# A decoder layer on 8 cores: rows B and C spread by TensorE products, expert weights loaded earlier, a new order on every engine

## The chip, the cores and the metric

One Trainium2 chip, all 8 NeuronCores, one launch. Each core has TensorE (PE), VectorE (DVE), ScalarE (ACT), GpSimd (POOL) and SyncE (SP, which only issues DMAs here), and 16 DMA engines. The metric is the device time of the slowest core in microseconds. The cores exchange nothing: core 2b + s computes the second (s = 1) or the first half of the rows of batch b.

## What is computed

A layer of three parts, each followed by a layer norm over x + part(x), on x of 4 x 256 x 256:

```
q, k = l2n(x @ Wq) / 4, l2n(x @ Wk);  v = silu(x @ Wv);  beta = sigmoid(x @ Wb)      16 heads of 16
S_t = S_(t-1) + k_t (beta_t (v_t - S_(t-1)' k_t))';   o_t = S_t' q_t                   delta rule, 256 steps
x = layernorm(x + (o * rsqrt(mean(o o) + eps) * o_norm) @ Wo)

xc = causal_conv4(ctx @ in_proj');  u = silu(xc + conv_b)                              256 channels
dt_lo, B, C = split(x_proj @ u, 8, 16, 16);  delta = softplus(dt_proj @ dt_lo + dt_b)
h_t[e, n] = h_(t-1)[e, n] exp(delta[e, t] A[e, n]) + delta[e, t] u[e, t] B[n, t]        16 states n
x = layernorm(x + (sum_n h_t[e, n] C[n, t] + D u) * silu(x))

x = layernorm(x + x + shared experts(x) + sum of 4 of 16 experts(x), gated)            256 -> 176 -> 256 each
```

## The kernel before

Every operation has a name (`plan.op(engine, name, which, us, after, takes, frees)`), an expected duration and what it waits for. `Plan.play` runs through these once at build time and fixes each engine's order and which of seven PSUM banks a result takes; bank 7 is for fillers, products of zeros (`keep_awake`) that stand ahead of some operations by the table `FILL`. Nothing is moved afterwards: every engine takes its list in order and waits on semaphores.

*Delta rule.* The 256 steps are 16 chunks (c) of 16. `P0` to `P3` (L598) make the products of keys and queries for four chunks each; VectorE masks them into `at_g` (L1141) and ScalarE copies the rest out (L884, `s_kc`). `solve0` to `solve2` on VectorE (L1070 to L1097) invert a triangular 16 x 16 matrix per head and chunk; ScalarE spreads the result into `tile_t` (the tile tile_k, L862). `UW0` to `UW3` (L663) give the chunk's vectors, of which the W half is masked into `tile_w` (L1147); `GQ0` to `GQ3` (L598 with L672) give the matrices that `top0` to `top3` (L1158) put into `steps`. Then the recurrence: `mv` c (L906) copies the state out of PSUM, `S` c (L609) makes the next one; `O` q makes the outputs, and `osq`, `osum`, `ors`, `on`, `wo`, `ln` norm and project one half of them (j = 0, 1). `times` (L890) and `wos` (L895) are masked copies on ScalarE.

*State space part.* Eight iterations i of two states: `decay` i on ScalarE (L856), `dbu` i = delta u B (L444; 0 to 3 on GpSimd, 4 to 7 on VectorE), `scan` i on VectorE (L1044, in place in one of four buffers), `add` i = h C (L1050), `sum` i on TensorE (L582, onto `ysum`). Ahead of them stand `rows` (x_proj @ u on TensorE, L564, and three copies on ScalarE), `dt` (TensorE L572, eight ScalarE operations L839 to L845, then three GpSimd ones L504 to L506 and du at L508).

B and C are 16 rows each of one element per time step, and `dbu` and `add` need each row on all 128 partitions. SP writes `rows` to DRAM (`keep_rows`, L462) and reads it back with a partition broadcast in four parts (`spread_rows`, L468 and L469). The expert weights w1 (three parts, 3.2 MB) stand behind the first loads on SP's queue; b1, b2 and w2 (3.2 MB) behind mv12 (`load_weights`, L473 to L477).

*Last part.* `yT` and `x3T` transpose, `score` and `gates` choose experts, and `hid` j (L745), `gated` j (VectorE), `turn` g (L756, ACT L961) and `out` g (L767) are the experts' products.

The step that sets the order, and the semaphore that the weights wait for:

```
            k = min(open_, key=lambda k: (ways[k][0], -way[k] - AHEAD[stage(k[1])]))
            def load_weights():
                sp.wait_ge(s_mv, 13)
```

## Time and profile before

| | |
|---|---|
| median of 3 runs | 141.72 us (141.26 to 142.17) |
| the profiled execution | 141.84 us, span 139.5 us on core 6, its slowest core |
| spans of the eight cores | 137.4 to 139.5 us |
| busy: PE, PEld, DVE, ACT, POOL | 109.0, 72.1, 84.0, 50.5, 19.8 us |
| DMA | 14.24 MB, of it 13.86 MB read from HBM |

PE is TensorE's products, PEld its weight loads (they overlap the products). A busy PE is not PE at its peak, and here 27.1 us of its time are fillers. Times below are microseconds from the span's start on core 6. A product of fp32 operands stands in the trace as two matmul records, one of bf16 operands as one.

### The profile page before, as it was taken

What the parts mean: (1) busy time and instruction counts of PE and PEld (TensorE: products, weight loads), DVE (VectorE), ACT (ScalarE), POOL (GpSimd) and SP (SyncE); (2) the same over time, 40 slices, a digit from 0 to 9 for tenths busy, and PEclk for the clock granted to TensorE, in tenths of its full rate; (3) what the DMA queues carried; (4) which work ended last, traced back from release to release, by engine and by line L of the source; (5) the groups of instructions that cost most, each with busy time, mean ns of one, the idle gap of its engine ahead of it and who ended that gap; (6) DMA issues with size and microseconds to landing.
All of it is one profiled execution on the core that took longest, in us unless ns stands there. A gap on an engine that the chain in (4) does not pass through costs nothing. (4 is left out here: it accounts for less than half of the span.)

```text
span 139.5 us, 3726 instructions; the slowest of 8 cores (137.4 to 139.5 us)
## 1 busy us (share of the span) xinstructions
PE 109.0 (78%) x1593; PEld 72.1 (52%) x1596; DVE 84.0 (60%) x162; ACT 50.5 (36%) x106; POOL 19.8 (14%) x19
## 2 busy tenths in 40 slices
PE   6489991999925925498996897529999998999950
PEld 2076561744404615366665763427444567788730
DVE  0035634389993596987999679984521877253021
ACT  3001896499935813065257503204001013011400
POOL 0000000000079999100000000030002000000001
PEclk9977999999996595555555559995999999999998
DMA  2999993000849860000000698998100000000001
GB/s 53 243 277 306 309 350 127 5 16 9 145 131 252 262 111 5 5 0 5 5 5 5 120 211 195 265 289 276 60 0 0 5 2 0 0 0 0 0 0 38
DMA packets 8650, 14.24 MB, mean 102 GB/s; under 512 B 641, under 2 KB 6331, under 8 KB 8507
## 3 DMA queue, kind: packets, MB, share of 16 engines
q1 hardware_dynamic: 8203, 13.64, 36.3%
q10 hardware_dynamic: 432, 0.38, 0.9%
q8 instruction: 12, 0.20, 0.6%
q14 instruction: 3, 0.02, 0.1%
HBM read 13.86 MB, written 0.16 MB: 101 GB/s over the span
## 5 line engine op out<-in xcount | busy, mean ns | idle before, releaser
L592 PE MATMUL bank<-zeros 128*128 128x512 bf16 x110 | 27.1, 400 | 1.4 <-DVE zeros L1248 1.2
L1044 DVE TENSOR_TENSOR_SCAN hst_all<-decay,hst_all 128x1024 f32<-128x1024 f32 x8 | 20.4, 2544 | 1.3 <-POOL hst_all L444 1.2
L592 PEld LDWEIGHTS bank<-zeros 128*128 128x128 bf16 x113 | 11.2, 101 | 14.6 <-issue 2.3
L856 ACT ACTIVATE decay<-delta,neg_a 128x255 f32<-128x255 f32 x32 | 13.6, 495 | 6.2 <-DVE hst_all L1044 4.7
L582 PE MATMUL bank<-hst_all,const 128*128 128x256 f32 x32 | 13.4, 576 | 2.8 <-DVE hst_all L1050 2.8
L745 PE MATMUL bank<-w,x3T 128*128 128x352 f32 x36 | 11.8, 464 | 0.0
L609 PE MATMUL bank<-mv,steps 64*32 64x16 f32 x496 | 9.7, 212 | 2.6 <-ACT mv L906 2.1
L514 POOL TENSOR_SCALAR ln_r<-ln_mv 128x1 f32<-128x1 f32 (+1 forms) x3 | 0.7, 222 | 77.4 <-DVEq L1007 41.3
L767 PE MATMUL bank<-w,hst_all 128*128 128x256 f32 (+1 forms) x50 | 11.6, 381 | 0.1
L582 PEld LDWEIGHTS bank<-hst_all,const 128*128 128x128 f32 x32 | 8.7, 290 | 5.3 <-DVE hst_all L1050 3.6
L444 POOL TENSOR_TENSOR hst_all<-du,bc_b 128x1024 f32<-128x1024 f32 x4 | 11.3, 2853 | 0.1
L609 PEld LDWEIGHTS bank<-mv,steps 64*32 64x32 f32 x496 | 8.1, 146 | 5.9 <-issue 2.9
L767 PEld LDWEIGHTS bank<-w,hst_all 128*128 128x128 f32 (+1 forms) x50 | 9.4, 190 | 2.1 <-ACT hst_all L961 0.4
L626 PE MATMUL bank<-early 128*128 128x256 f32 x32 | 8.6, 416 | 2.2 <-DMA early<-in_xk 2.2
L906 ACT ACTIVATE mv<-bank 128x64 f32<-128x64 f32 x16 | 3.5, 219 | 16.0 <-PE bank L609 12.5
L961 ACT ACTIVATE hst_all<-bank 128x512 f32<-128x512 f32 (+1 forms) x7 | 3.9, 551 | 14.5 <-PE bank L756 14.3
L626 PEld LDWEIGHTS bank<-early 128*128 128x128 f32 x32 | 6.2, 200 | 5.1 <-DMA early<-in_xk 3.1
L598 PE MATMUL bank<-vkp,tile_w 32*32 32x32 f32 x256 | 4.8, 237 | 4.4 <-issue 4.4
L1236 DVE TENSOR_TENSOR bc_b<-bank,early 128x352 f32<-128x352 f32 x9 | 4.7, 523 | 5.6 <-PE bank L745 5.0
L1158 DVE SCALAR_TENSOR_TENSOR steps<-bank,const,steps 128x256 f32<-128x256 f32 x16 | 6.6, 475 | 2.4 <-PE bank L598 2.4
L598 PEld LDWEIGHTS bank<-vkp,tile_w 32*32 32x32 f32 x256 | 4.1, 149 | 7.2 <-issue 7.2
L745 PEld LDWEIGHTS bank<-w,x3T 128*128 128x128 f32 x36 | 6.4, 190 | 2.6
(136 smaller groups left out, 140.7 us busy)
## 6 DMA issues: line engine op xcount, KB each, us to landing
w<-in_w SPq DMA_DIRECT2D x3, 1056.0 KB, 16.5
bc_b<-scr_x SPq DMA_DIRECT2D x4, 512.0 KB, 10.6
w<-in_w SPq DMA_DIRECT2D x1, 1664.0 KB, 18.4
early<-in_b SPq DMA_DIRECT2D x1, 1584.0 KB, 11.9
w<-in_w SPq DMA_DIRECT2D x1, 1536.0 KB, 22.2
bc_c<-scr_x SPq DMA_DIRECT2D x4, 256.0 KB, 11.7
early<-in_qvb SPq DMA_DIRECT2D x1, 768.0 KB, 10.0
late<-in_late SPq DMA_DIRECT2D x1, 528.0 KB, 10.9
```

The costliest lines, as they stand in the source:

```text
L444: return engine.tensor_tensor(h, du[:, :, :].unsqueeze(1).broadcast_to([P, NS, 2, L]), bc_b[:, NS * i:NS * i + NS, :].unsqueeze(2).broadca ...
L582: mm = pe.matmul(o[:, 0:2 * OWN].rearrange("p (e t) -> p e t", e=2), ident, hst[i % NH][:, n, :, L - OWN:L], start=(i == 0 and n == 0), st ...
L592: pe.matmul(bank[IDLE_BANK][:, 0:IDLE_N], zeros[:, 0:P], zeros[:, :], start=True, stop=True)
L598: mm = pe.matmul(o[to:to + TP, at], stationary[r].rearrange("p g n -> p (g n)"), moving[r], start=start, stop=True, skip_group_check=True)
L609: mm = pe.matmul(out_at(half, odd, slice(to, to + TP)), steps[r, odd, place(half, c), kind, :, :].rearrange("p g n -> p (g n)"), mv[r, 2 * ...
L626: mm = pe.matmul(to, w, xT[:, kt, :], start=(kt == 0), stop=(kt == KT - 1))
L745: mm = pe.matmul(o[:, 0:FB], x3T[:, kt, :], w1[:, kt, FB * j:FB * j + FB], start=(kt == 0), stop=(kt == KT - 1))
L767: pe.matmul(o[:, 0:D], hT[r, f, :], w2[r, f, :], start=(f == 0), stop=False)
L856: act.activation(decay[i % 2][:, n, e, 1:L], delta[:, e, 1:L], ACT.Exp, scale=neg_a[:, e, NS * i + n:NS * i + n + 1]).then_inc(s_decay, 1)
L1044: dve.tensor_tensor_scan(h, flat(decay[i % 2][:, :, :, :]), h, 0.0, ALU.mult, ALU.add).then_inc(s_scan, 1)
L1158: note(dve.scalar_tensor_tensor(out=to, in0=o, scalar=state_mask[:, HT * odd + g:HT * odd + g + 1], in1=to, op0=ALU.mult, op1=ALU.add))
L1236: link(dve.tensor_tensor(h, take(key)[:, 0:FB], b1[:, FB * j:FB * j + FB], ALU.add))
```

## The change

B and C no longer pass through DRAM. `rows` makes them on TensorE at three places of the partitions (0, 32 and 64, C behind B in the free direction, 128 columns); ScalarE copies them out and rounds them to bf16 (`part1`), GpSimd subtracts (`rest` 0), ScalarE rounds the remainder (`part2`, two copies), GpSimd subtracts again (`rest` 1). The tile `parts` then holds three bf16 numbers whose sum is the fp32 one. `spread` n on TensorE multiplies them with a column of ones and zeros that is broadcast over 128 columns, so that row n stands on all partitions, and `spread` n on ScalarE copies it into `bc`. `dbu` and `add` wait for two of these (`s_bc`).

On SP's queue all first loads stand in the order of their use, and only a third of w1 behind them; the rest of w1 waits for `s_kc` = 4 (ScalarE's copies of P0 to P3), with all of w2 behind it. b1 and b2 stay behind mv12. Wb is loaded unrepeated and spread by a GpSimd copy. The `UW` masks move from VectorE to ScalarE. decay waits for delta alone. The planner's durations and its rule of choice change, a table `LATER` shifts 17 operations, and six fillers come ahead of spread 8, while those of UW0 go from 38 to 16.

```
-SSM = ("decay", "dbu", "scan", "add", "sum", "bc")
-AHEAD = {"ssm": 0.0, "else": 20.0}
+W_ENGINE = "act"
+LOADS = dict(xk=5.4, wq=.9, const=.5, ctx=.9, wvb=1.0, rest=1.0, late=2.5)
 POOL_DBU = range(0, 4)
+LATER = {
+    ("act", "UW3", 0): -1.5, ("act", "decay", 5): 1, ("act", "mv1", 0): -4, ("act", "neg_a", 0): 1, ("act", "part2", 0): -1,
...
-FILL = {("k", 0): 9, ("P0", 0): 8, ("dt", 0): 8, ("UW0", 0): 38, ("wo1", 0): 9, ("yT", 0): 26, ("x3T", 0): 12, ("score", 0): 3}
+FILL = {("k", 0): 9, ("P0", 0): 8, ("dt", 0): 8, ("spread", 8): 6, ("UW0", 0): 16, ("wo1", 0): 9, ("yT", 0): 26, ("x3T", 0): 12, ("score", 0): 3}
...
+        rows = sb("rows", [P, BC])
+        rest = sb("rest", [P, BC])
+        parts = sb("parts", [P, BC], BF16)
+        part = sb("part", [P, BC], BF16)
+        sel = sb("sel", [P, DS], BF16)
...
-        bc_b = sb("bc_b", [P, DS, L])
-        bc_c = sb("bc_c", [P, DS, OWN])
+        bc = sb("bc", [P, DS, BC])
+        bc_b, bc_c = bc[:, :, 0:L], bc[:, :, L:BC]
...
@@ -449,39 +469,32 @@
         @block.sync
         def _(sp):
             sp.dma_start(xk[:, :, :], xk_d.rearrange("(k p) n -> p k n", p=P)).then_inc(s_xk, 16)
-            sp.dma_start(const[:, :], const_d).then_inc(s_const, 16)
-            sp.dma_start(qvb[:, :, :], qvb_d.rearrange("(k p) n -> p k n", p=P)).then_inc(s_qvb, 16)
+            sp.dma_start(wq[:, :, :], wq_d.rearrange("(k p) n -> p k n", p=P)).then_inc(s_wq, 16)
+            sp.dma_start(const[:, 0:C_ALL - P], const_d[:, 0:C_ALL - P]).then_inc(s_const, 16)
+            sp.dma_start(cx[:, :], ctx_d).then_inc(s_ctx, 16)
+            sp.dma_start(wvb[:, :, :], wvb_d.rearrange("(k p) n -> p k n", p=P)).then_inc(s_wvb, 16)
+            sp.dma_start(xproj[:, :, :], xproj_d.rearrange("(e p) k -> p e k", p=P)).then_inc(s_xproj, 16)
+            sp.dma_start(dtproj[RTD:RTD + DR, :], dtproj_d).then_inc(s_dtproj, 16)
+            sp.dma_start(const[:, C_ALL - P:C_ALL], const_d[:, C_ALL - P:C_ALL]).then_inc(s_ident, 16)
             sp.dma_start(router[:, :], router_d).then_inc(s_router, 16)
             sp.dma_start(late[:, :, :], late_d.rearrange("(k p) n -> p k n", p=P)).then_inc(s_late, 16)
             for j in range(3):
+                if j == 1:
+                    sp.wait_ge(s_kc, NQ)
                 c_ = slice(FB * W1_PARTS * j, FB * W1_PARTS * (j + 1))
                 sp.dma_start(w1[:, :, c_], w1_d.rearrange("(k p) n -> p k n", p=P)[:, :, c_]).then_inc(s_w1[j], 16)
 
-            def keep_rows():
-                sp.wait_ge(s_rows, 2)
-                sp.dma_start(scr_x, rows[:, :]).then_inc(s_kept, 16)
-
-            def spread_rows(j):
-                if j == 0:
-                    sp.wait_ge(s_kept, 16)
-                n = BCS * j
-                sp.dma_start(bc_b[:, n:n + BCS, :], scr_x[n:n + BCS, :].partition_broadcast(P)).then_inc(s_bc_b[j], 16)
-                sp.dma_start(bc_c[:, n:n + BCS, :], scr_x[DS + n:DS + n + BCS, L - OWN:L].partition_broadcast(P)).then_inc(s_bc_c[j], 16)
+            for j in range(2):
+                f_ = slice(W2_PARTS * j, min(FT, W2_PARTS * (j + 1)))
+                sp.dma_start(w2[:, f_, :], w2_d.rearrange("(f p) n -> p f n", p=P)[:, f_, :]).then_inc(s_w2[j], 16)
 
             def load_weights():
                 sp.wait_ge(s_mv, 13)
                 sp.dma_start(b1[:, :], b1_d.partition_broadcast(P)).then_inc(s_b1, 16)
                 sp.dma_start(b2[:, :], b2_d).then_inc(s_b2, 16)
-                for j in range(2):
-                    f_ = slice(W2_PARTS * j, min(FT, W2_PARTS * (j + 1)))
-                    sp.dma_start(w2[:, f_, :], w2_d.rearrange("(f p) n -> p f n", p=P)[:, f_, :]).then_inc(s_w2[j], 16)
 
             for name, which in order["sp"]:
-                if name == "rows":
-                    keep_rows()
-                elif name == "bc":
-                    spread_rows(which)
-                elif name == "weights":
+                if name == "weights":
                     load_weights()
                 elif name == "give":
...
+            def remainder(last):
+
+                at = slice(64, ROWS) if last else slice(0, ROWS)
+                pool.wait_ge(s_parts, 3 if last else 1)
+                if last:
+                    pool.tensor_tensor(parts[at, :], rest[at, :], part[at, :], ALU.subtract).then_inc(s_split, 1)
+                else:
+                    pool.tensor_tensor(rest[at, :], rows[at, :], parts[at, :], ALU.subtract).then_inc(s_split, 1)
+                pool.wait_ge(s_split, 2 if last else 1)
+
+            def step_inputs():
+
                 pool.wait_ge(s_u, 1)
                 pool.tensor_tensor(du[:, :, :], delta[:, :, :], u[:, :, :], ALU.mult).then_inc(s_du, 1)
 
...
             link(pool.memset(half_power[:, :], -0.5))
+            pool.wait_ge(s_const, 16)
+            pool.tensor_copy(sel[:, :], col("sel")).then_inc(s_sel, 1)
+            pool.wait_ge(s_wvb, 16)
+            pool.tensor_copy(wb.rearrange("p k (h n) -> p k h n", n=DH),
+                             wvb[:, :, D:D + H].unsqueeze(3).broadcast_to([P, KT, H, DH])).then_inc(s_wb, 1)
             for name, which in order["pool"]:
...
                 for e in range(2):
-                    mm = pe.matmul(o[0:RTD + DR, 0:L], xproj[:, e, :], u[:, e, :], start=(e == 0), stop=(e == 1))
+                    pe.matmul(o[0:RTD + DR, 0:L], xproj[:, e, 0:RTD + DR], u[:, e, :], start=(e == 0), stop=(e == 1))
+                for e in range(2):
+                    mm = pe.matmul(o[0:ROWS, L:BC], xproj[:, e, RTD + DR:RTD + DR + ROWS], u[:, e, L - OWN:L], start=(e == 0), stop=(e == 1))
...
+            def spread(n):
+
+                o = fill(f"bc{n}")
+                if n == 0:
+                    pe.wait_ge(s_sel, 1)
+                    pe.wait_ge(s_parts, 2)
+                    pe.wait_ge(s_split, 2)
+                filled(f"bc{n}", pe.matmul(o[:, 0:BC], sel[0:ROWS, n:n + 1].broadcast_to([ROWS, P]), parts[0:ROWS, :], start=True, stop=True))
+
...
                     spread(tile_t, mn(at_g[:, :]), s_tile_t)
+                if name[:2] == "UW":
+                    q = int(name[2])
+                    o = mn(take(f"R{q}")[:, 4 * CQ * DH:6 * CQ * DH])
+                    for g in range(HT):
+                        act.activation(tile_w[:, 2 * CQ * q:2 * CQ * q + 2 * CQ, g, :], o, ACT.Copy,
+                                       scale=head_minus[:, g:g + 1]).then_inc(s_tile_w, 1)
                 if name[:2] == "mv":
...
                     act.activation(dtlo[RTD:RTD + DR, :], o[RTD:RTD + DR, 0:L], ACT.Copy).then_inc(s_dtlo, 1)
-                    act.activation(rows[:, 0:L - OWN], o[0:2 * DS, 0:L - OWN], ACT.Copy, scale=is_second[0:2 * DS, :]).then_inc(s_rows, 1)
-                    act.activation(rows[:, L - OWN:L], o[0:2 * DS, L - OWN:L], ACT.Copy).then_inc(s_rows, 1)
+                    act.activation(rows[0:ROWS, 0:L - OWN], o[0:ROWS, 0:L - OWN], ACT.Copy, scale=is_second[0:ROWS, :]).then_inc(s_rows, 1)
+                    act.activation(rows[0:ROWS, L - OWN:BC], o[0:ROWS, L - OWN:BC], ACT.Copy).then_inc(s_rows, 1)
                     act.wait_ge(s_dtlo, 1)
                     act.wait_ge(s_rows, 2)
                     free("xdbl")
+                elif name == "part1":
+                    act.activation(parts[0:ROWS, :], rows[0:ROWS, :], ACT.Copy).then_inc(s_parts, 1)
+                elif name == "part2":
+                    act.wait_ge(s_split, 1)
+                    act.activation(parts[32:64, :], rest[32:64, :], ACT.Copy).then_inc(s_parts, 1)
+                    act.activation(part[64:ROWS, :], rest[64:ROWS, :], ACT.Copy).then_inc(s_parts, 1)
+                elif name == "spread":
+                    key = f"bc{which}"
+                    signal(act.activation(bc[:, which, :], take(key)[:, 0:BC], ACT.Copy), s_bc, which + 1, key)
+                elif name == "neg_a":
...
-                if name[:2] == "UW":
-                    q = int(name[2])
-                    o = mn(take(f"R{q}")[:, 4 * CQ * DH:6 * CQ * DH])
-                    dve.tensor_tensor(tile_w[:, 2 * CQ * q:2 * CQ * q + 2 * CQ, :, :], o.unsqueeze(2).broadcast_to([P, 2 * CQ, HT, C]),
-                                      head_minus.unsqueeze(1).unsqueeze(3).broadcast_to([P, 2 * CQ, HT, C]), ALU.mult).then_inc(s_tile_w, 1)
```

What this moves is shown by the rows of the engines' programs. ScalarE, from the copies of rows on (rows: the three copies out of the bank; neg_a: two; steps: `times`; delta, sp_l, sp_z, sp_w: `dt`), before:

```order
L936 ACTIVATE dtlo<-bank 8x256
L937 ACTIVATE rows<-bank,const 32x128
L938 ACTIVATE rows<-bank 32x128
L833 ACTIVATE neg_a<-const 128x32
L834 ACTIVATE neg_a<-neg_a 128x32
L890 ACTIVATE steps<-vkp,const 128x64x16 x4
L839 ACTIVATE delta<-bank,const 128x256
L840 ACTIVATE sp_l<-bank,const 128x256
```

and of the change, from the end of `dt` (vkp: the copies of P2 and P3; late: `wos`; tile_k: `tile_t`; bc: the spreads):

```order
L900 ACTIVATE sp_w<-sp_w,const 128x512
L1007 ACTIVATE bc<-bank 128x384
L939 ACTIVATE vkp<-bank 128x8x16 x2
L1007 ACTIVATE bc<-bank 128x384
L945 ACTIVATE steps<-vkp,const 128x64x16 x4
L1007 ACTIVATE bc<-bank 128x384
L950 ACTIVATE late<-late,const 128x2x256
L917 ACTIVATE tile_k<-at_g,const 128x32x16 x2
L1007 ACTIVATE bc<-bank 128x384
L958 ACTIVATE tile_w<-bank,const 128x8x16 x2
```

`dt` has moved ahead of `times`, and the copies of P2 and P3, for which the weights wait, behind `dt`.

TensorE, from the products of `dt` to GQ0 (zeros: fillers; tile_k as weights: UW; dtlo: `dt`), before:

```order
L592 MATMUL bank<-zeros 128x512 x8
L572 MATMUL bank<-dtlo,dtproj 128x256 x2
L592 MATMUL bank<-zeros 128x512 x38
L654 MATMUL bank<-zeros 128x4x16
L663 MATMUL bank<-vkp,tile_k 32x2x16 x64
L672 MATMUL bank<-ekq,const 128x256
```

and of the change (parts, sel: the spreads):

```order
L639 MATMUL bank<-zeros 128x512 x8
L610 MATMUL bank<-dtlo,dtproj 128x256 x2
L620 MATMUL bank<-parts,sel 128x384 x4
L639 MATMUL bank<-zeros 128x512 x16
L705 MATMUL bank<-zeros 128x4x16
L714 MATMUL bank<-vkp,tile_k 32x2x16 x32
L620 MATMUL bank<-parts,sel 128x384
L714 MATMUL bank<-vkp,tile_k 32x2x16 x32
```

Sixteen spreads stand in the program, four ahead of UW0 and one each between the later steps.

VectorE, from the last scan to the gating of y (hst_all: scan and adds; the first two late rows: ln1; z: the gate's input), before:

```order
L1044 SCALAR_TENSOR_TENSOR hst_all<-decay,hst_all 128x1024
L1181 TENSOR_TENSOR late<-late,bank 128x256
L1183 BN_STATS ln_st<-late 128x6
L1185 BN_AGGR ln_mv<-ln_st 128x2
L1050 TENSOR_TENSOR hst_all<-hst_all,bc_c 128x4x128 x2
L1012 TENSOR_SCALAR late<-late,ln_mv,ln_r 128x256 x2
L1195 TENSOR_SCALAR z<-late,const 128x256
L1196 SCALAR_TENSOR_TENSOR z<-late,const,z 128x256
L1050 TENSOR_TENSOR hst_all<-hst_all,bc_c 128x4x128
```

and of the change:

```order
L1111 SCALAR_TENSOR_TENSOR hst_all<-decay,hst_all 128x1024
L1117 TENSOR_TENSOR hst_all<-hst_all,bc 128x4x128
L1243 TENSOR_TENSOR late<-late,bank 128x256
L1245 BN_STATS ln_st<-late 128x6
L1247 BN_AGGR ln_mv<-ln_st 128x2
L1117 TENSOR_TENSOR hst_all<-hst_all,bc 128x4x128
L1079 TENSOR_SCALAR late<-late,ln_mv,ln_r 128x256 x2
L1257 TENSOR_SCALAR z<-late,const 128x256
```

One add has moved ahead of ln1, and the last one ahead of the norm and of z.

## Rows read from the trace of the kernel before

**Rows 1.** Chain of waits, its end. Columns: start, us, what.

```profile
97.70 4.53 PE bank L592 x21
103.31 0.23 PE bank L716 x2
```

**Rows 2.** Timeline of VectorE (start, us, what); core 6, last row core 4.

```profile
27.69 1.09 DVE L1070 STREAM_TRANSPOSE a_own<-at_g 128x512 f32<-128x512 f32 x1
...
39.90 1.10 DVE L1096 TENSOR_TENSOR tt<-tt,beta_t 128x512 f32<-128x512 f32 x1
41.04 1.08 DVE L1097 STREAM_TRANSPOSE at_g<-tt 128x512 f32<-128x512 f32 x1
...
41.44 0.79 DVE L1096 TENSOR_TENSOR tt<-tt,beta_t 128x512 f32<-128x512 f32 x1
```

**Rows 3.** Timeline of GpSimd, then all dbu and all scans (ns min/median/max).

```profile
39.19 1.27 POOL L504 TENSOR_TENSOR sp_w<-sp_w,sp_z 128x512 f32<-128x512 f32 x1 [38.37 <-ACT sp_w L845]
40.53 1.61 POOL L505 TENSOR_TENSOR sp_l<-sp_l,sp_w 128x512 f32<-128x512 f32 x1
...
L444 POOL TENSOR_TENSOR hst_all<-du,bc_b x4: 2352/2355/4349, 44.9 to 53.8; 128x1024 f32<-128x1024 f32 x4
...
L1044 DVE TENSOR_TENSOR_SCAN hst_all<-decay,hst_all x8: 2280/2288/4349, 47.4 to 88.8; 128x1024 f32<-128x1024 f32 x8
```

**Rows 4.** Timeline of ScalarE.

```profile
30.26 4.27 ACT L890 ACTIVATE steps<-vkp,const 128x1024 f32<-128x1024 f32 x4
...
38.32 0.72 ACT L845 ACTIVATE sp_w<-sp_w,const 128x512 f32<-128x512 f32 x1
...
42.15 1.33 ACT L862 ACTIVATE tile_k<-at_g,const 128x512 f32<-128x512 f32 x2 [2.50 <-DVE at_g L1097]
...
114.97 0.60 ACT L961 ACTIVATE hst_all<-bank 128x512 f32<-128x512 f32 x1 [2.63 <-PE bank L756]
```

**Rows 5.** Timeline of TensorE; brackets: idle before, and its end.

```profile
7.38 2.76 PE L626 MATMUL bank<-early 128*128 128x256 f32 x8 [2.19 <-DMA early<-in_xk]
...
19.09 2.01 PE L598 MATMUL bank<-ekq,tile_k 32*32 32x48 f32 x169
23.91 0.46 PE L598 MATMUL bank<-ekq,tile_k 32*32 32x48 f32 x23 [2.81 <-issue]
...
53.70 0.58 PE L598 MATMUL bank<-vkp,tile_w 32*32 32x32 f32 x26 [4.11 <-issue]
...
57.88 0.90 PE L663 MATMUL bank<-vkp,tile_k 32*32 32x32 f32 x50 [2.06 <-issue]
...
62.10 1.22 PE L672 MATMUL bank<-ekq,const 128*128 128x256 f32 x2
...
64.26 0.75 PE L609 MATMUL bank<-mv,steps 64*32 64x16 f32 x39
...
67.63 2.07 PE L582 MATMUL bank<-hst_all,const 128*128 128x256 f32 x4
```

**Rows 6.** DMA queues, 45.0 to 51.4, then 51.4 to 52.6: packets, MB, share.

```profile
q1 hardware_dynamic: 1235, 1.33, 79.7%
...
q8 instruction: 1, 0.02, 4.9%
```

**Rows 7.** Busy time by stretch: PE, PEld, DVE, ACT, POOL, PEclk, DMA share, GB/s.

```profile
3.00:21.50 18.50, 15.90 (x215) 9.88 (x213) 7.09 (x25) 8.24 (x12) 0.00 (x0) 0.91 0.96 296
...
62.00:80.00 18.00, 15.38 (x493) 11.80 (x485) 15.82 (x20) 9.65 (x31) 0.00 (x0) 0.50 0.13 26
112.00:134.50 22.50, 21.87 (x102) 16.67 (x101) 8.76 (x27) 4.12 (x8) 0.00 (x0) 1.00 0.00 0
```

**Rows 8.** Timeline, where the attention ends (ScalarE) and x_own (VectorE).

```profile
84.53 0.38 ACT L913 ACTIVATE sq_k<-bank 128x256 f32<-128x256 f32 x1 [1.70 <-PE bank L609]
...
99.21 0.48 DVE L1202 SCALAR_TENSOR_TENSOR x<-late,const,x 128x256 f32<-128x256 f32 x1
```

**Rows 9.** Spans of the cores.

```profile
core 2: 137.4 us, clock 0.844
```

226 lines of the change are left out of this document (127 added, 99 removed).

## The prediction

> **What bounds the kernel now.** I began at the end of the chain of waits and went backwards. The time from the state sums to the first product with y is TensorE's alone: the last sums end at 97.70, and then the filling products of yT (26 by the table FILL, 21 of them in one row) run until yT at 103.3 [rows 1]. VectorE had finished y, gate and x_own at 99.7 [rows 8], so yT starts where "last sum + 5.5 us" falls, and everything behind it (36.2 us up to the span's end at 139.5) follows at a fixed distance. The question is when the last sum ends.
>
> Ahead of it lies one thread. The solve on VectorE runs from 27.69 to 42.12 [rows 2]; ScalarE turns it into tile_t by 43.48 [rows 4]; TensorE then runs UW, GQ and the 15 state steps S, with the O products and four sums between them, until osq1 can start at 84.53 [rows 8]; behind osq1 come osum1, on1, the last scan, ln1, three adds, and the last sums: 13.2 us. The timeline of TensorE shows what slows the middle: at 21.1, 49.6 and 55.8 it waits for nothing but its own instructions ("issue": 2.81, 4.11 and 2.06 us) [rows 5]. The second gap ends 1.3 us after an instruction packet lands, and in the 6.4 us before this packet the DMA engines carried only the rows B and C [rows 6]. From there the stream advances by one block of instructions (some 128 matmul records) per 4 us, whatever the work: 53.70, 57.88, 61.51, 65.47. The clock is at 1.2 GHz there (0.50, against 1.00 in the last stages) [rows 7], so one sum takes 2.07 us [rows 5] and at 2.4 GHz about half of it.
>
> VectorE and GpSimd hinder each other. The first scan took 4.35 us and the others 2.28; the dbu of GpSimd that meets it took 4.35 where the others took 2.35 [rows 3]. Each waited for a whole instruction of the other.
>
> **The change, step by step,** in the times of core 6, whose execution took 141.84 us; that is 0.1% over the median of 141.72.
>
> *Start.* k waits until 7.38 for xk, which shares the engines with ctx and xproj from ScalarE's queue [rows 5, 6]. Now one queue carries xk, wq, const, ctx, wvb, and only a third of w1 behind them. I let k start at 5.7 (the wait goes from 2.2 to 0.5 us). But v (1.93) now stands ahead of P0, and k, q, ssk, xe, ssq, b, v and the 8 fillers take 13.0 us back to back by the spacings of before: P0 at 18.7 (19.09 before). Its block of instructions ends in P2 as before; with the distance of before (19.09 to 23.91, less 0.5 as no load runs beside it any more) P2 resumes at 23.0. Behind it stand 2 rows products more but no v. P3's at_g is done at 26.4: the solve starts at 26.5, **1.2 us earlier**. Bounds: 0 (k as before) and 2.
>
> *The solve.* Softplus moves ahead of times (4.27 us of ScalarE [rows 4]), so sp_w is ready at about 33.6 instead of 39.04. GpSimd's three subtractions and additions, du and dbu 0 fall out of the solve's shadow into the solve, and two subtractions for the parts are new: 1.0 + 1.0 + 3 x 1.27 + 1.27 + 2.35 = 9.4 us of two-input work on GpSimd beside 14.4 us of VectorE. Rows on what that costs: L1096 starts 0.56 us before GpSimd's L504 ends, and takes 1.10; L505 starts 0.47 us before L1096 ends and takes 1.61 instead of 1.27 [rows 2, 3]. On core 4, where L504 has less left, L1096 takes 0.79 [rows 2]. So tensor_tensor against tensor_tensor blocks as scan against dbu does; the stream transposes (1.09 and 1.08) show nothing. If the two engines alternate, I count waits of 0.3 and 0.9 in part 0, 1.3, 1.0 and 1.3 in part 1, and 0.9 (dbu 0) in part 2, less what falls under the reductions: **5.3** at most, about 3.0 if VectorE goes first with both of its paired instructions, 0 if only scans were hit. I take **+4.1**. With it tile_t ends at 43.48 - 1.2 + 4.1 = 46.4. The new work on ScalarE (part1, part2, three spreads at about 0.5 each, a little under L961's 0.60 for 512 columns [rows 4]) is hidden: it is done with wos at about 40.8.
>
> The Trainium skill (SBUF — State Buffer, "Who interferes with whom") says that a VectorE instruction with two SBUF inputs and a GpSimd one that reads SBUF exclude each other for a whole instruction; by it the term is 5.3 and the sum 141.2, and by the scans alone it would be 135.9. The trace agrees with the rule in both pairs above.
>
> *UW to S3.* The rows' copies (3 MB) are gone, but two thirds of w1 and all of w2 (5.3 MB) are issued once s_kc is 4. P3's copy on ScalarE stands behind softplus and spread 0, so this is at about 34.7; at 0.296 MB/us, the rate of the first loads [rows 7], they run to about 54.5, again across UW and GQ. The block that began late at 53.70 is asked for when TensorE enters UW1 (about 47 now). Unhindered a block takes 3.9 us from request to use (the period in rows 5); beside weights I add 1.1 (between 0 and the 2 to 3 us that the copies cost): usable at 52.0, when TensorE has waited under 1 us. The next two follow at 56.5 and 60.4 (57.88 and 61.51 before). GQ2 and S3 are done at 61.8; before, S3 is done at 65.0. From tile_t's end that is 15.4 instead of 21.5 us: **-6.1**. The tile_w products on ScalarE (2 x 0.27) cost what VectorE's 0.42 did.
>
> The Trainium skill (Runtime: NRT & Kernel Launch, "Instruction fetch mechanics") calls the crossing of a block mostly hidden. With no stall at all S3 would be done 3.5 us earlier and the sum be 136.5; rows 5 show stalls even with idle DMA engines (2.06 us), so here the trace decides against it.
>
> *S3 to osq1.* Before, from 65.0 to 84.5. TensorE gets, compared at this mark, GQ3 (2.2, from 62.10 to 64.26 [rows 5]), six fillers (2.6 at 1.2 GHz, 1.3 at 2.4: 21 take 4.53 at the latter [rows 1]), eight spreads (0.35 each: 384 columns at 1.2 GHz are three quarters of a filler there, 0.32), less one O part (0.56): +5.7 to +7.0. Fillers and the first sum stand together, nearly 5 us without a hole; if the clock rises there, the four sums, wo0 and GQ3 save up to 4, which leaves 1.7 to 7.0. Nothing tells the clock beforehand, so I take the middle, **+4.3**. Spreads on ScalarE fit into the 0.5 us for which it waits after each mv. VectorE, freed of UW and vt, has its adds done earlier and waits here.
>
> *osq1 to the last sum.* Behind on1 stand now scan 7, add 6, ln1, add 7, instead of add 4, scan 7, ln1, add 5, add 6, lnorm, z, add 7; and the last sum has one sum ahead of it, not two. 0.4 + 0.4 + 1.25 + 1.05 + 2.3 + 0.65 + 1.25 + 0.7 + one sum (1.3) + hops (0.5) = 9.8 instead of 13.2: **-3.4**. lnorm, z and y_out come while the fillers of yT run (until 5.5 us behind the sum) and are covered; without that cover they would cost 2 us.
>
> *Behind yT* the same products run in another order, TensorE being busy 21.87 of 22.5 us [rows 7]: 0. w1, w2 have landed, b1 is issued near 78 and needed at 108: 0.
>
> Sum: -1.2 + 4.1 - 6.1 + 4.3 - 3.4 = -2.3. The slowest of eight cores counts, the spans differ by 2 us now (core 2: 137.4 [rows 9], core 6: 139.5), and each waits on loads of its own in another stage: +0.5. 141.84 - 1.8 = **140.0 us**.
>
> **Rivals.**
> A, the forecast: 138.7 to 141.3, chance 0.42.
> B: VectorE becomes the bound: the mutual waiting costs 3.0 only and the clock stays up through the sums. -1.1 and -2.0 more: 136.9; with the stalls gone too, 133.4. For it: core 2 spans 137.4 already [rows 9]; against it: 0.50 over 18 us with TensorE busy for 15.4 of them [rows 7]. 0.20.
> C, slower: the mutual waiting. If the solve pays 5.3, and scans 1 and 2 each meet one of dbu 2 and dbu 3 (these wait for spreads 5 and 7, so they come late) at 2.07 each [rows 3], VectorE loses 9.4 and not 4.1: 145.3, of which about 1 hides under TensorE's thread: 144.2. It turns the sign once this waiting costs more than 5.9. 0.17.
> D: the instruction block waits for the whole of the weights, as it did for the copies. Usable at 54.5 + 2.2 = 56.7, the third at 64.3 instead of 60.4: +3.9, 143.9. Against it: at 21.1 a block came after 2.8 us beside weights [rows 5]. 0.11.
> E: the payments eat the gains (the clock never rises, +2.7, but part of the mutual waiting falls away): 140.3 to 143.1, no change that can be told. 0.10.
>
> **How the numbers follow.** This kernel's runs tell 1% from no change: 140.3 and 143.1 are the bounds. Faster: 0.30 of A's 0.42 (its range reaches over 140.3) and B: 0.50. Same: the rest of A, E, and 0.04 of C and D: 0.26. Slower: 0.24. The range 136.0 to 144.2 reaches from B to C and leaves out 0.2; A's own is 138.7 to 141.3.
>
> **What will show it.** Right: the solve starts near 26.5 and takes 17 to 20 us instead of 14.4, with the 512-element products that meet GpSimd at about 2 us instead of 0.99; no q8 packet waits until 54; osq1 near 85.6; last sum 9.8 behind it; yT 5.5 behind that. Wrong, and how: a solve of 14.4 us (then B); a gap over 4 us in UW or GQ (D); scans of 4.3 us (C); a clock of 1.00 between 62 and 80 (B); osq1 to last sum above 12.

## The result and the profile after

Measured over four runs each: 148.86 us with the change (147.29 to 149.73) against 141.94 before; the ratio is 1.051, with a 95% interval of 1.044 to 1.058. One of the four runs before took 147.11 us, in a slower state that comes up now and then whatever the kernel; the ratio leaves such runs out. The change makes the kernel 5% slower; the forecast was 140.0 us, with a range up to 144.2. The profiled execution took 149.22 us.

The view of the cores of the kernel after (us from the first to the last instruction, mean granted clock of TensorE; the times before are at [rows 9] and in the profile of before):

```profile
core 0: 137.8 us, clock 0.885
core 1: 137.5 us, clock 0.862
core 2: 144.4 us, clock 0.752
core 3: 145.2 us, clock 0.733
core 4: 136.9 us, clock 0.898
core 5: 140.3 us, clock 0.852
core 6: 147.4 us, clock 0.749
core 7: 142.6 us, clock 0.772
```

Four cores (0, 1, 4 and 5) end near where cores ended before (137.4 to 139.5): between 136.9 and 140.3. The four others end 3 to 10 us later than that, at a much lower clock, and the slowest counts. The lines of the page of core 6 (40 slices of 3.7 us; PEclk is the granted clock in tenths, DMA the busy share of the DMA engines), and last the PEclk of the page of before:

```profile
span 147.4 us, 3776 instructions; the slowest of 8 cores (136.9 to 147.4 us)
PEclk9998885788755566557887588866888888888886
DMA  4999000000599995000000037000000000000001
...
PEclk9977999999996595555555559995999999999998
```

From the fourth slice on no slice is above 8, where before most outside the middle stood at 9. The busy time by stretch (columns as in [rows 7]), first of core 0, then of core 6, says it sharper:

```profile
3.00:10.00 7.00, 7.00 (x29) 4.91 (x28) 0.43 (x1) 2.14 (x4) 0.80 (x2) 1.00 0.90 235
108.00:134.00 26.00, 24.49 (x110) 18.14 (x109) 12.20 (x37) 4.12 (x8) 0.00 (x0) 1.00 0.00 1
...
3.00:10.00 7.00, 6.69 (x25) 4.07 (x24) 0.43 (x1) 1.20 (x2) 0.45 (x1) 1.00 0.93 243
12.00:20.00 8.00, 8.00 (x149) 5.74 (x151) 6.23 (x13) 7.11 (x10) 0.00 (x0) 0.81 0.37 130
108.00:134.00 26.00, 26.00 (x99) 17.90 (x97) 13.17 (x40) 3.23 (x7) 0.78 (x2) 0.81 0.00 1
```

Cores 2, 3, 6 and 7 are granted 0.81 from 10 us on, wherever they are not at 0.50 (1.2 GHz); cores 0, 1, 4 and 5 are granted 1.00 (2.4 GHz) there, as all eight were before [rows 7]. Behind yT TensorE is all there is, and 0.81 costs 4.5 us: core 6 takes 38.5 us from yT to the last normalisation, where every core took 34.0 before. Ahead of yT the fillers stretch the distance from the last sum from 5.5 us to 6.7 on cores 2, 3 and 7, and to 7.4 on core 6, where the clock is at 0.50 from 97.8 to 101.2:

```profile
99.18 7.79 PE L639 MATMUL bank<-zeros 128*128 128x512 bf16 x26
106.80 0.44 PE L769 MATMUL bank<-const,y 128*128 128x128 f32 x2
```

In all five executions that were recorded by core, two cores of each die were so, not always the same ones, but always cores 0 and 1, 2 and 3, 4 and 5, or 6 and 7 together.

The rest of the thread, from the same instructions in the timelines (us; mv4 is the start of ScalarE's copy of S3's result; "solve" is from its first transpose to the end of its last; "mean" is over the eight cores of the profiled execution, here and below "the mean core"):

| stretch | core 6 before | core 6 after | mean of 8 before | mean of 8 after |
|---|---|---|---|---|
| start of the solve | 27.7 | 27.4 | 28.7 | 26.0 |
| solve | 14.4 | 18.4 | 14.4 | 17.5 |
| tile_t's end to mv4 | 21.3 | 19.3 | 19.9 | 19.6 |
| mv4 to osq1 | 19.7 | 22.7 | 19.1 | 22.7 |
| osq1 to the last sum's end | 13.2 | 10.1 | 13.3 | 9.9 |
| last sum to yT | 5.5 | 7.4 | 5.5 | 6.1 |
| yT to the last normalisation | 34.0 | 38.5 | 34.0 | 36.1 |

The solve of core 6, VectorE and then GpSimd beside it, answers to [rows 2, 3]:

```profile
33.31 1.98 DVE L1150 TENSOR_TENSOR two<-a_own,tt 128x512 f32<-128x512 f32 x2
36.76 3.91 DVE L1150 TENSOR_TENSOR two<-tt,a_own 128x512 f32<-128x512 f32 x2
42.15 2.62 DVE L1163 TENSOR_TENSOR tt<-tt,beta_t 128x512 f32<-128x512 f32 x1
...
37.85 1.95 POOL L519 TENSOR_TENSOR delta<-delta,sp_l 128x512 f32<-128x512 f32 x1
39.97 1.83 POOL L535 TENSOR_TENSOR du<-delta,u 128x512 f32<-128x512 f32 x1 [0.18 <-POOL delta L519]
41.89 2.34 POOL L464 TENSOR_TENSOR hst_all<-du,bc 128x1024 f32<-128x1024 f32 x1
```

The second pair of L1150 takes 3.91 where the first takes 1.98, and L1163 2.62 where L1096 took 1.10: with 0.6 in part 0 that is 4.1 us, each piece beside a GpSimd instruction with two SBUF operands. Later, in the timeline of VectorE of core 0, two more meet dbu 2 and dbu 3 (a scan takes 2.29 else, an add 0.68):

```profile
52.03 6.58 DVE L1111 TENSOR_TENSOR_SCAN hst_all<-decay,hst_all 128x1024 f32<-128x1024 f32 x2 [0.32 <-ACT decay L911]
62.69 2.78 DVE L1117 TENSOR_TENSOR hst_all<-hst_all,bc 128x512 f32<-128x512 f32 x1
```

And TensorE's thread behind tile_t on core 6 still has both gaps of [rows 5]:

```profile
56.28 0.40 PE L645 MATMUL bank<-vkp,tile_w 32*32 32x32 f32 x20 [2.29 <-issue]
60.59 0.76 PE L714 MATMUL bank<-vkp,tile_k 32*32 32x32 f32 x40 [1.78 <-issue]
```

### The profile page after: what moved, and what is told of

Same layout as the page of the kernel before. It is cut to its first block, busy times and chain, and to the rows that moved or that the text cites. A ratio compares the mean times of both kernels' runs of the same rounds, so it can differ in the third digit from the quotient of the medians.

```text
span 147.4 us, 3776 instructions; the slowest of 8 cores (136.9 to 147.4 us)
## 1 busy us (share of the span) xinstructions
PE 117.1 (79%) x1600; PEld 75.6 (51%) x1600; DVE 88.4 (60%) x158; ACT 61.8 (42%) x133; POOL 23.8 (16%) x23
## 4 chain that ended last, share of the span: by engine, by line
PE 48%; DVE 31%; issue 9%; ACT 6%; DMA 3%; POOLq 0%; DVEq 0%; POOL 0%; ACTq 0%
PE bank L639 9%; PE bank L820 9%; PE bank L798 9%; DVE hst_all L1111 8%; PE bank L677 5%; DVE two L1150 4%; PE bank L645 3%; DVE steps L1220 3%; DMA early<-in_xk 3%; ACT decay L911 3%; DVE hst_all L1117 2%; PE bank L809 2%; DVE hst_all L464 2%; DVE two L1143 2%; DVE tt L1163 2%
## 5 line engine op out<-in xcount | busy, mean ns | idle before, releaser
L639 PE MATMUL bank<-zeros 128*128 128x512 bf16 x97 | 30.0, 472 | 1.2 <-DVE zeros L1310 1.2
L639 PEld LDWEIGHTS bank<-zeros 128*128 128x128 bf16 x97 | 11.0, 116 | 16.3 <-issue 14.6
L820 PE MATMUL bank<-w,hst_all 128*128 128x256 f32 (+1 forms) x50 | 13.8, 439 | 0.0
L798 PE MATMUL bank<-w,x3T 128*128 128x352 f32 x36 | 13.8, 538 | 0.0
L464 POOL TENSOR_TENSOR hst_all<-du,bc 128x1024 f32<-128x1024 f32 x4 | 11.4, 2849 | 13.9 <-ACT bc L1007 13.8
L820 PEld LDWEIGHTS bank<-w,hst_all 128*128 128x128 f32 (+1 forms) x50 | 11.0, 222 | 2.6 <-ACT hst_all L1028 0.3
L629 PE MATMUL bank<-hst_all,const 128*128 128x256 f32 x32 | 11.2, 493 | 1.3 <-DVE hst_all L1117 1.3
L629 PEld LDWEIGHTS bank<-hst_all,const 128*128 128x128 f32 x32 | 7.3, 241 | 3.4 <-DVE hst_all L1117 2.5
L1007 ACT ACTIVATE bc<-bank 128x384 f32<-128x384 f32 x16 | 7.7, 483 | 2.5 <-PE bank L620 2.2
L1298 DVE TENSOR_TENSOR bc<-bank,early 128x352 f32<-128x352 f32 x9 | 4.7, 523 | 6.7 <-PE bank L798 6.2
L1117 DVE TENSOR_TENSOR hst_all<-hst_all,bc 128x512 f32<-128x512 f32 x8 | 7.4, 940 | 0.5 <-DVE steps L1220 0.3
## 6 DMA issues: line engine op xcount, KB each, us to landing
w<-in_w SPq DMA_DIRECT2D x3, 1056.0 KB, 10.3
```

What stands on the lines that cost most here:

```text
L464: return engine.tensor_tensor(h, du[:, :, :].unsqueeze(1).broadcast_to([P, NS, 2, L]), bc_b[:, NS * i:NS * i + NS, :].unsqueeze(2).broadca ...
L629: mm = pe.matmul(o[:, 0:2 * OWN].rearrange("p (e t) -> p e t", e=2), ident, hst[i % NH][:, n, :, L - OWN:L], start=(i == 0 and n == 0), st ...
L639: pe.matmul(bank[IDLE_BANK][:, 0:IDLE_N], zeros[:, 0:P], zeros[:, :], start=True, stop=True)
L798: mm = pe.matmul(o[:, 0:FB], x3T[:, kt, :], w1[:, kt, FB * j:FB * j + FB], start=(kt == 0), stop=(kt == KT - 1))
L820: pe.matmul(o[:, 0:D], hT[r, f, :], w2[r, f, :], start=(f == 0), stop=False)
L1007: signal(act.activation(bc[:, which, :], take(key)[:, 0:BC], ACT.Copy), s_bc, which + 1, key)
```

## Experiment group 1: what takes the clock down

Theory T: the 0.81 comes of the first products. In the kernel after, k, q, ssk, xe, ssq, b and v follow each other without a hole on all cores, since their loads land in time; before, most cores had one or two holes between 5 and 12 us (a hole is a stretch in which TensorE does nothing). Rivals: something later in the change; a condition of the chip that has nothing to do with the kernel.

**e1_ctx_act.** One thing undone:

```diff
-            sp.dma_start(cx[:, :], ctx_d)...      (and xproj, dtproj)
+            act.dma_start(cx[:, :], ctx_d)...     (and xproj, dtproj)
```

> The changed kernel with one thing undone: ctx, xproj and dtproj are loaded from ScalarE's queue beside xk again, as in the kernel before. Theory T (the granted clock of 0.81 on four cores comes from the first stage: all eight cores run the dense fp32 products k, q, b, v together from 4.4 to 6.4 us on, where before each had holes in this stretch): k starts near 7 us again with a hole ahead of it, the clock of every core is 1.00 behind yT, yT to the last normalisation takes 34.0 us on all cores, and the time is 141.0 to 143.5. Rival R1 (the clock is set by what the change adds later, spreads, fillers and weights between 34 and 60 us): the clock is still 0.81 on four cores, 148 to 151 us. Rival R2 (a state of the chip, whatever the kernel): the kernel before shows it too in this call, above 146 us.

Measured: 1.00 on every core outside the stretches at 0.50 in the profiled execution, and no core's mean clock under 0.83 in all four; 33.7 us from yT to the end. 145.57 us, ratio to before 1.016 (1.010 to 1.023). T holds; the time is over the forecast one, since the solve starts 2.6 us later than with the change (mean 28.7).

**e2_no_fill.** `FILL` without `("k", 0): 9, ("P0", 0): 8`.

> The changed kernel without the 9 filling products ahead of k and the 8 ahead of P0. Theory T in its sharper form (what counts is how densely TensorE is busy in the first 10 us, filling products with zeros counting as well): no 0.81 clock, the last 34 us at 1.00 on all cores, 141 to 144 us (the first products may run at 1.2 GHz, up to 3 us). If only the fp32 products with data count: 0.81 on four cores as in the changed kernel, 147 to 151 us. R1: the same 147 to 151 us.

Measured: no 0.81 in four executions, 146.11 us, 1.022 (1.016 to 1.029). Here TensorE has no hole either, once it has begun, but the clock is at 1.2 GHz until 8 to 13 us. So it is not the absence of a hole by itself.

**f1_q_late.** One load moved in the kernel after:

```diff
-            sp.dma_start(wq[:, :, :], ...)        (behind xk)
             sp.dma_start(const[:, 0:C_ALL - P], ...)
             sp.dma_start(cx[:, :], ctx_d)...
+            sp.dma_start(wq[:, :, :], ...)
```

> The changed kernel with one load moved: Wq comes behind const and ctx on SP's queue instead of ahead of them, so that TensorE has a hole ahead of q of about 1.0 to 1.5 us, near 7 us. Theory T (the 0.81 clock needs all cores densely busy from about 5 to 10 us): it goes away, 1.00 behind yT on all cores; the solve starts about 1 us later than in the changed kernel; 1.0% to 2% slower than the kernel before (144.5 to 146.5 where that one takes 143.4), as the mutual waiting stays. Rival T2 (only the load from ScalarE's queue, or the slow first products, took the clock's fall away; a hole is nothing): 0.81 on four cores, 148 to 151 us.

The timeline of TensorE, first of core 0 of the kernel after, which runs on without a gap, then of core 0 of this kernel:

```profile
4.42 3.62 PE L677 MATMUL bank<-early 128*128 128x256 f32 x16
7.87 1.02 PE L686 MATMUL bank<-sq_k,const 128*128 128x512 f32 x2
...
4.99 1.97 PE L677 MATMUL bank<-early 128*128 128x256 f32 x8
9.30 1.97 PE L677 MATMUL bank<-early 128*128 128x256 f32 x8 [2.34 <-DMA early<-in_wq]
```

Measured: 1.00 on all cores in four executions of four, 142.88 us, ratio 1.010 (1.001 to 1.019). Moving this one load makes the kernel 4 points faster (a point is 1% of the time before). The hole of 1.9 to 2.5 us stands on cores 0, 4 and 6 of the profiled execution; cores 1, 3 and 7 have none, but are at 1.00 only from 9.5 to 10.4 us on. P0 is late by 1.0 us on the mean core; the solve starts only 0.3 us later. It is not the chip either: e5_pool_behind, measured on the same chip as e1 and e2, and f3_weights_late and f4_scan_early, on the same chip as f1 (all three below), do have cores at 0.81.

**e4_before_loads and f2_before_dense** are attempts at the converse: the kernel before with the loads of the change (split so that q needs only Wq; in f2 const without the identity too).

> The kernel before with the first loads of the changed one: xk alone first, then Wq, const, ctx, Wv with Wb, xproj, dtproj, all on SP's queue. Nothing else is changed. Theory T: k starts 1 to 2 us earlier on every core, the holes of 8 to 12 us close, and four cores fall to 0.81 at about 10 us: 146 to 149 us, yT to the last normalisation 38.5 us on them. R1 and R2: 1.00 behind yT on all cores, 140.3 to 142 us.

> The kernel before with the first loads of the changed one, now with const's 128 columns of the identity behind the others too, which an earlier run left ahead of Wv and Wb (there four of the cores kept a hole of 1 to 2 us at 6 to 9 us). Theory T: without the hole, pairs of cores fall to 0.81 at about 10 us in some or all of the executions, and these take 147 to 149 us. Rival (what stands behind the first products in the changed kernel, v ahead of P0 and Wb spread by GpSimd, is needed too): 1.00 behind yT, 142.5 to 143.5 us, no change.

Both missed: 1.00 throughout, ratios 1.000 (0.996 to 1.004) and 1.004 (1.000 to 1.009), over ten executions each. They did not close the hole: xe stands ahead of q in that kernel's order and waits for ctx. The timeline of core 0 of f2_before_dense:

```profile
8.66 1.13 PE L561 MATMUL bank<-early 128*128 128x256 f32 x4 [1.64 <-DMA early<-in_ctx]
```

**g4_before_dense2** is f2_before_dense with xe behind ssk:

```diff
+PLAN.order["pe"].remove(("xe", 0)); PLAN.order["pe"].insert(PLAN.order["pe"].index(("ssk", 0)) + 1, ("xe", 0))
```

> The kernel before with the first loads of the changed one (as in f2_before_dense) and xe behind ssk on TensorE, so that the hole of 1.6 us in which it waited for ctx is gone: k, q, ssk, xe, ssq and b stand without a hole from 5 to 13 us. Theory T (all cores densely busy with these products at 1.00 up to about 10 us bring the 0.81): pairs of cores at 0.81 from 10 to 11 us on, 146 to 149 us in most executions. Rival (something else of the changed kernel is needed, as v ahead of P0, or GpSimd's and the loads' doings): 1.00 behind yT, 141 to 143.5 us.

Measured: 148.23 us (147.23 to 149.83) where the kernel before took 141.64 beside it, and two to six cores at 0.81 in six executions of six. The timeline of TensorE of core 2, then its last stretch, then its span:

```profile
4.99 3.92 PE L632 MATMUL bank<-early 128*128 128x256 f32 x16
8.75 1.02 PE L641 MATMUL bank<-sq_k,const 128*128 128x512 f32 x2
9.61 1.03 PE L561 MATMUL bank<-early 128*128 128x256 f32 x4
...
108.00:134.00 26.00, 26.00 (x101) 18.75 (x100) 12.26 (x38) 3.23 (x7) 0.00 (x0) 0.81 0.00 1
...
core 2: 145.4 us, clock 0.738
```

That is T in the kernel before, with none of the new steps in it but the loads and xe's place. Over all runs here, by the mean clock of the cores (under 0.79): kernels in which most cores go through k, q, ssk, xe, ssq at 1.00 without a hole had cores at 0.81 in 24 executions of 25; the changed kernel's variants with a hole or a slow start in 3 of 74, the kernel before in 1 of 71 (in two more of these some cores lie between, at 0.80 to 0.81). What makes it rare but possible there is open.

How many cores it takes can be counted in the twenty profiled executions, one of each kernel here; this count was made afterwards, and no run tests it. On nine dies at least three of the four cores ran at 1.00 and without a hole over 0.3 us between 7 and 10 us, and on all nine cores fell to 0.81; on the 31 dies with two such cores or fewer none did. g4 has both cases: on its die 0 three cores were so (core 1 came to 1.00 only at 10.3), and cores 2 and 3 fell at 10.7 and 10.5; on its die 1 cores 5 and 7 came to 1.00 at 9.9 and 10.0, and no core fell. What falls is both cores of a pair or the whole die: in the kernel after one pair of each die in all five executions, in g4 and in f4_scan_early (below) a whole die in five of six each. The 0.81 outlasts idle stretches: on core 6 of the kernel after TensorE is busy for 0.70 of the 12 us from 36 on, and 0.81 comes back at 53.4.

The Trainium skill (TensorE: Matmul & The Clock Gate, Part 1) tells of a peak-current limiter that takes a whole die to 13/16 of the clock once three of its cores run dense matmuls, and holds it while the load lasts. The traces agree on the level (0.81) and on the third core. They disagree on the die where only a pair fell, as cores 2 and 3 and not 0 and 1 in the kernel after, and on the load where 0.81 outlasts it, as on core 6. That the limiter is what acts here, these runs do not show.

## Experiment group 2: where the gain behind tile_t went

With the clock at 1.00 the change is still 1% slower than before instead of 1.3% faster. The step that the prediction valued most, -6.1 us from tile_t's end to S3, is -2.0 on core 6 and -0.3 on the mean core.

**f3_weights_late.**

```diff
                 if j == 1:
-                    sp.wait_ge(s_kc, NQ)
+                    sp.wait_ge(s_mv, 8)
```

> The changed kernel with the last two parts of w1 and both of w2 issued once ScalarE has made mv7 (near 71 us) instead of once P is done (near 35 us). They land before 92, w1's second part is needed near 115. Theory W (the weights' traffic holds up the packets of instructions between 45 and 62 us, where TensorE waits for its own instructions): these gaps (2.4 and 1.3 us in UW and GQ on core 0) shrink to under 1 us in sum, S0 and mv4 come 1.5 to 3 us earlier. Rival (the blocks come at their own pace of about 3.9 us each, whatever the traffic): the gaps stay within 0.5 us of what they are. The time in either case within 1 us of the changed kernel's, 147 to 150, as the clock at 0.81 and VectorE set it.

Measured: tile_t's end to S0 7.8 us instead of 10.9 (means), but to mv4 19.3 instead of 19.6. 152.03 us, with four to six cores at 0.81, and above the kernel after by 3 us: the weights now move between about 73 and 100 us, and on its slowest core, 6, TensorE waits 3.47 us for instructions until 85.6. In the timeline of TensorE of core 1 the first gap is gone, and a wait for VectorE has come up:

```profile
54.89 0.76 PE L714 MATMUL bank<-vkp,tile_k 32*32 32x32 f32 x40 [1.54 <-issue]
...
60.26 1.19 PE L725 MATMUL bank<-ekq,const 128*128 128x256 f32 x2 [1.66 <-DVEq L1058]
```

**f4_scan_early.** On ScalarE neg_a and decay 0 ahead of tile_t, on VectorE scan 0 ahead of top0:

```diff
+for e_, w_, to_ in (("act", ("neg_a", 0), ("tile_t", 0)), ("act", ("decay", 0), ("tile_t", 0)), ("dve", ("scan", 0), ("top0", 0))): ...move
```

> The changed kernel with ScalarE's neg_a and decay 0 ahead of tile_t and VectorE's scan 0 ahead of top0, where VectorE has a hole of 6.3 us. Theory V (VectorE is the bound from top0 to scan 7: it has no idle time there and two of its instructions wait 2.1 us each for GpSimd): everything up to osq1 comes 2.0 to 2.3 us earlier on the cores at 1.00, yT 1.5 to 2.3 us earlier, and the time falls by 1 to 2.3 us, to 146.5 to 148 with the clock at 0.81. Rival (TensorE's thread with the blocks of instructions sets osq1): no change within 0.5 us, or a loss of up to 1 us where tile_t comes later behind decay 0.

Measured: 148.74 us, four or six cores at 0.81. Scan 0 starts 8 us earlier, but tile_t's end to mv4 is 19.1. On core 3, at 1.00, TensorE waits for its instructions as before:

```profile
53.69 0.53 PE L645 MATMUL bank<-vkp,tile_w 32*32 32x32 f32 x20 [2.78 <-issue]
```

**g1_weights_mid** (f1_q_late with `sp.wait_ge(s_at, NQ)`, weights from 27 us on) and **g2_both** (g1 with f4's moves):

> The changed kernel with Wq loaded behind ctx (as in f1_q_late, which keeps the clock at 1.00) and with the last two parts of w1 and both of w2 issued when VectorE has P3's product (near 27 us) instead of when ScalarE has copied it behind softplus (near 35). Theory W (the weights' traffic holds up the packets of instructions in UW and GQ): the loads are over at tile_t's end, the gaps in which TensorE waits for its instructions shrink as with the late weights, and tile_t's end to S0 takes 7.8 us instead of 10.9. Theory P (two bounds stand side by side up to mv4: the blocks of instructions, and the scans with decay on VectorE and ScalarE; taking one away leaves the other): tile_t's end to mv4 stays at 19.0 to 19.5 us, the time within 0.7% of f1_q_late's ratio of 1.010. Rival to P (the blocks alone bound this stage): mv4 3 us earlier, 2% less time.

> g1_weights_mid and f4_scan_early together: weights issued near 27 us, neg_a and decay 0 ahead of tile_t, scan 0 ahead of top0. Theory P: with both bounds moved, tile_t's end to mv4 falls from 19.4 us to 16 or 17, which neither edit gave alone; osq1 to follow 2 to 3 us earlier, the time 1.5% to 2% under f1_q_late's, that is 0.99 to 1.00 of the kernel before. Rival (some third thing sets mv4, as top1's VectorE work or the clock of 1.2 GHz): over 18.5 us still, no gain.

Measured, means of eight cores in the profiled execution:

| kernel | tile_t's end to S0 | to mv4 | ratio to before |
|---|---|---|---|
| after | 10.9 | 19.6 | 1.051 |
| f1_q_late | 10.9 | 19.4 | 1.010 (1.001 to 1.019) |
| g1: weights at 27 us | 7.3 | 19.2 | 1.016 (1.008 to 1.023) |
| f4: scan 0 early | 11.3 | 19.1 | - |
| g2: both | 7.2 | **15.9** | 0.992 (0.988 to 0.997) |

Alone the edits give 0.2 us (g1 under f1_q_late) and 0.5 (f4 under the kernel after), together 3.5 (g2 under f1_q_late). Two chains reach mv4 within half a microsecond of each other: TensorE's blocks of instructions, late beside the weights' traffic, and the scans with the decays between the tops and copies on VectorE and ScalarE, late since scan 0 no longer stands in the hole behind tile_t. The 15.9 is near the 15.4 that the prediction counted, in an order of work that it did not have in mind. The timeline of TensorE of core 1 of g2_both:

```profile
51.44 0.38 PE L645 MATMUL bank<-vkp,tile_w 32*32 32x32 f32 x20 [0.22 <-issue]
...
55.37 0.54 PE L714 MATMUL bank<-vkp,tile_k 32*32 32x32 f32 x40 [2.04 <-issue]
```

## Experiment group 3: what the mutual waiting costs

**e5_pool_behind** (the kernel after) and **h2_f1_pool_behind** (f1_q_late):

```diff
                 pool.wait_ge(s_sp, 1)
+                pool.wait_ge(s_turned, 1)
```

> The changed kernel with one wait more: GpSimd's three subtractions and additions of softplus, du and dbu 0 wait until VectorE's solve is done. Theory M (VectorE's and GpSimd's products of two SBUF operands exclude each other, 4.0 us of the solve on core 6): the solve takes 14.4 to 15.1 us instead of 18.45, the 512-element products of L1150 0.99 each again, tile_t ends 3.5 us earlier; softplus, du and dbu 0 then end near 50, before scan 0 could start, so that the time falls by 2 to 3.5 us, to 145.5 to 147.3 with the clock at 0.81 on four cores. Rival (the solve's length comes from something else, or the time is set by instruction blocks in UW and GQ): the solve as before the edit, or a shorter solve and 148 to 150 us.

> f1_q_late (the changed kernel with Wq behind ctx, clock at 1.00) with the wait of e5_pool_behind: GpSimd's softplus, du and dbu 0 begin when the solve is over. This prices the mutual waiting in the solve, 3.8 us on the mean core, without the disturbance of the clock that e5_pool_behind had. Theory M: the solve takes 14.4 us; tile_t's end to mv4 grows by 1.3 us as in e5_pool_behind, since dbu 1 to 3 then meet scans; the last normalisation ends 2 us earlier than in f1_q_late, a ratio to the kernel before of 0.995 instead of 1.010. Rival (what the solve gains is all lost again behind it, as TensorE's blocks and the scans are the bound): the ratio stays at 1.005 to 1.010.

Measured for e5: the solve takes 14.4 us on the mean core, as before the change, and tile_t ends 2.4 us earlier. The timeline of VectorE of core 0:

```profile
37.01 1.96 DVE L1151 TENSOR_TENSOR two<-tt,a_own 128x512 f32<-128x512 f32 x2
...
40.45 0.69 DVE L1164 TENSOR_TENSOR tt<-tt,beta_t 128x512 f32<-128x512 f32 x1
```

The median, 148.12, tells little: four of its five executions had cores at 0.81, the fifth took 142.29. h2 has the clock at 1.00 and gives the price: ratio 0.996 (0.993 to 0.999) against 1.010. The solve is 3.9 us shorter, 2.3 of it come back between tile_t and mv4 (21.7 instead of 19.4), as forecast in kind and more than the 1.3 in size; by the ratios 2 us reach the end.

**g3_dbu_dve** and **h1_no_pool_dbu** on top of g2_both: dbu 2 and 3, then all, on VectorE, and du behind the solve.

```diff
+for i_ in (2, 3): PLAN.order["pool"].remove(("dbu", i_)); PLAN.order["dve"].insert(..., ("dbu", i_))
+POOL_DBU = range(0, 2)
```

> g2_both with dbu 2 and 3 computed by VectorE (1.22 us each) instead of GpSimd (2.35 each). Theory M (a scan and an add wait 2.1 us each for these two on GpSimd): scan 1 and add 0 take 2.3 and 0.7 us again, VectorE's thread is 4.2 - 2.4 = 1.8 us shorter and the time 0.5 to 1.8 us under g2_both's: about 0.985 of the kernel before. Rival (VectorE is not the bound any more with g2's edits): scans free of the waiting, and the time as g2_both's within 0.4 us or up to 1 us over it.

> g3_dbu_dve with dbu 0 and 1 on VectorE too, and GpSimd's du behind the solve; only softplus' three instructions of GpSimd still meet the solve. Theory M: the last product of the solve takes 1.0 instead of 2.6 us and one of L1150's pairs less, so that the solve falls from 18.3 to about 16.3 us; dbu 0 and scan 0 (3.5 us) fit into VectorE's hole of 4.2 us ahead of top0 but begin 1.3 us later than scan 0 did, and dbu 1 costs 1.25: the time 0.5 to 1.5 us under g3_dbu_dve's, about 0.98 of the kernel before. Rival (du, dbu 0 and scan 0 now stand in a row behind the solve and hold up top0): 0 to 1 us over g3_dbu_dve.

Measured: 0.989 (0.981 to 0.997) and 0.981 (0.975 to 0.987). Scans all take 2.3 us in g3, but it gains only 0.3 points over g2_both, within the uncertainty: with scan 0 early, those two meetings were nearly off the path, or the 1.22 us that each dbu now takes on VectorE ate their price. In h1 the solve is down to 16.3 as forecast, for 0.8 points more, which is again within the intervals.

## Experiment group 4: the distance from the last sum to yT

**h3_yT_13** (g3_dbu_dve with `("yT", 0): 13`), the control **k2_before_yT_13** (the kernel before with 13), **k1_all** (h1 with 13) and **k3_all_yT_6** (h1 with 6):

> g3_dbu_dve with 13 instead of 26 filling products ahead of yT. In it the last sum ends at 94.4 on core 0, VectorE's gate (y ready) at 96.6, and yT starts at 99.9 behind the fillers. Theory: nothing but the fillers holds yT; it starts 2.7 us earlier (26 take 5.5 us), the clock stays at 1.00 behind it, and the time falls by 2.5 us. Rival (the fillers keep the clock up): a part of the products behind yT runs at 0.50 on some cores and takes back up to 3 us. It shows how much of the 5.5 us behind the last sum, which the prediction took as fixed, the time needs.

> The kernel before with 13 filling products ahead of yT and nothing else: a control of how much of h3_yT_13's gain belongs to the change. In the kernel before y is ready 1.2 us behind the last sum and the fillers take 5.5, so the same 2.7 us should be had: ratio 0.981, with the clock at 1.00 behind yT. If the clock falls to 0.50 behind yT on some cores, 0.99 to 1.01.

> h1_no_pool_dbu (ratio 0.981) and h3_yT_13 (13 filling products ahead of yT instead of 26, 2.7 us) together: the two lie in different stretches, so the gains should add: 0.981 - 0.019 = 0.962, or, by h3_yT_13's 0.961 less the 0.8% that h1_no_pool_dbu was under g3_dbu_dve, 0.953. If y is ready later than the 13 fillers end, yT waits for VectorE and up to 1 us of it is lost.

> k1_all with 6 filling products ahead of yT: they take 1.3 us, y is ready 2.2 to 2.5 us behind the last sum, so yT would wait for VectorE and start 0.2 to 0.5 us earlier than in k1_all, with a hole of about 1 us ahead of it. If the clock stays at 1.00 behind yT: 0 to 0.4% under k1_all. If the hole lets it fall to 0.50 on some cores: 1 to 3 us over k1_all.

Measured: h3 0.961 (0.956 to 0.966), k2 0.976 (0.971 to 0.981), k1 0.956 (0.947 to 0.964), k3 0.949 (0.941 to 0.956). TensorE of core 0 of h3, then its stretch behind yT:

```profile
93.75 2.97 PE L641 MATMUL bank<-zeros 128*128 128x512 bf16 x13
96.55 0.38 PE L771 MATMUL bank<-const,y 128*128 128x128 f32 x2
...
101.00:127.00 26.00, 25.40 (x116) 19.06 (x115) 12.32 (x37) 4.30 (x9) 0.00 (x0) 1.00 0.00 1
```

The distance from the last sum to yT falls by 2.8 us (5.45 to 2.64) and the clock stays at 1.00. Half of these fillers were pure loss, in the kernel before as well: with this edit alone it gains 2.4 of the 3.9 points that separate h3 from it. With 6, yT waits for y instead:

```profile
94.91 0.41 PE L772 MATMUL bank<-const,y 128*128 128x128 f32 x2 [1.02 <-DVE y L1271]
```

k1_all and k3_all_yT_6 lie within each other's intervals. Against k2_before_yT_13, which has as many fillers ahead of yT, k1_all is 2% faster (0.956 to 0.976). That is the change without its effect on the clock, and with three orders mended: the weights earlier, scan 0 early, and GpSimd's du behind the solve and its dbu on VectorE. What the last would give the kernel before was not tried.

## Why the prediction was wrong

Point by point, in its own steps, core 6:

- *Start*, -1.2 forecast: -0.3 on core 6, -2.7 on the mean core, so outside its bounds of 0 and 2 there. Right in sign. But the products "back to back" that it counts are what sets off the clock, and they were priced in time alone.
- *The solve*, +4.1: +4.0, mean +3.2. Right, in size and place: L1150's second pair and the last product pay.
- *UW to S3*, -6.1: -2.0, on the mean core -0.3. **Wrong**, twice. "Beside weights I add 1.1" undersized the blocks' delay: the first usable at 56.3 instead of 52.0. The weights were issued at 38.3 on core 6, not at 34.7, and moved until 58.0; its own end for them, 54.5, does not follow from its figures either (5.3 MB at 0.296 MB/us from 34.7 is 52.6). And the thread was taken as TensorE's alone, when scan 0 had been moved behind top0; f3, g1 and f4 show that either bound holds mv4 by itself. It also took the gap of 4.11 us of core 6 for all cores, which was long for it: the mean core had 19.9 us to lose from, not 21.3.
- *S3 to osq1*, +4.3: +3.0, mean +3.6. The size lies within its bounds of 1.7 and 7.0, but by luck. The clock that it left open did rise: on core 0 it was 1.00 from 65.3 to 78.9, where all of 62 to 80 had been at 0.50, and by its own working that leaves 1.7. What fills the stretch instead is VectorE, which it let wait: busy for 21.0 of 22.7 us on the mean core, for 16.9 of 19.1 before. The stretch takes 22.4 us on core 0 with a mean clock of 0.91 in it, and 22.7 on core 6 with 0.76. The long hole of TensorE in it on core 0 is a wait for a copy mv that stands on ScalarE behind a decay, and this decay had waited 2.83 us for a scan. Core 6 from 75 to 88 us, before and after (the third busy time is VectorE's), then TensorE's hole on core 0:

```profile
75.00:88.00 13.00, 10.03 (x180) 6.88 (x181) 10.66 (x14) 5.83 (x17) 0.00 (x0) 0.67 0.76 158
75.00:88.00 13.00, 8.78 (x256) 6.09 (x255) 12.15 (x12) 7.29 (x22) 0.00 (x0) 0.73 0.08 25
...
78.18 1.14 PE L656 MATMUL bank<-mv,steps 64*32 64x16 f32 x64 [3.83 <-ACT mv L966]
```

- *osq1 to the last sum*, -3.4: -3.0, mean -3.35. Right.
- *Last sum to yT*, 5.5 us: 5.5 on the cores at 1.00, 6.7 at 0.81, 7.4 on core 6. The fillers are there as it says, but h3 shows that 2.8 us of them cover nothing, so that this part was no fixed distance.
- *Behind yT*, 0: +4.5 on core 6, 0 or a little less on the cores at 1.00. **Wrong**, and this is the miss behind most of the loss (with the same clock as before, f1_q_late is 1% slower and not 5%). It counted products and took the clock of [rows 7] as given; the runs show 0.81 in its place on four cores, at 4.5 us in this stretch.
- *Rival C* (slower): its mechanism, scans meeting dbu 2 and dbu 3, came true in kind (4.38 and 2.78 us), and g3 gained 0.3 points by their removal. *Rival D*'s time for the first block, 56.7, is near what it did (56.3), but not its reason: the packet moved at 53.9 on core 6, while the weights ran until 58.0. *Rival B*'s sign, a clock of 1.00 between 62 and 80, showed for 10 to 14 us on every core that was not at 0.81, without the 2.0 us that it was to bring. No rival had a clock that falls; the range ended at 144.2 because of it.

The steps sum to 8.1 us on core 6's thread up to the last normalisation (-0.3 +4.0 -2.0 +3.0 -3.0 +2.0 +4.5, rounding apart), of which 6.4 are the clock's, in the last two. f1_q_late, which differs by one load's place, gives the same from the other side: 1.051 to 1.010. The mutual waiting is worth 1.4 points (h2), the two bounds ahead of mv4 1.8 (f1_q_late to g2).

## What to carry to other kernels

Look at the granted clock of every core, not of the slowest alone, and treat the end of a hole in TensorE's work at the start as an event with a possible cost for the whole kernel: the kernel with Wq later, and a hole of 2 us ahead of q on three cores, was 4% faster than the one without. Before a stall's removal is counted as gain, ask which second chain arrives at the same point; here two edits gave 0.2 and 0.5 us alone, and 3.5 together. Where a step comes out at the forecast size, check that it did so for the forecast reason: the stretch up to osq1 did not. And a filler is a wait like any other: test how many are needed.

## What the hardware did that I had not expected

- A third level of TensorE's clock, 0.81, from 10 to 11 us into the kernel to its end, on two, four or six cores at once and always on both cores of a pair (0 and 1, 2 and 3, 4 and 5, 6 and 7). What TensorE had done in the traces: products of the first stage, without a hole and at 1.00, on at least three cores of that die.
- The last stretch, with all eight cores at 1.00 and TensorE busy for 24.3 to 25.6 of 26 us on each (108 to 134 us of f1_q_late), did not set it off.
- A product of VectorE with 64 columns (0.26 us before) took 0.86 on core 6 beside a GpSimd subtraction of 16 partitions that took 0.91: small instructions wait for each other too.
